# First images made ready in another order, and the last image stored in four pieces

**Trace summary.** The page is one execution under the profiler, slowest core; times in us unless marked ns, Lnnn a source line. Parts: engine busy times, 40 slices in busy tenths (PEclk is TensorE's granted clock), DMA queues, the critical chain, the costliest instruction groups (busy, mean ns, idle before and its releaser), DMA issues.

```text
span 3672.9 us, 167555 instructions
## 1 busy us (share of the span) xinstructions
PE 3608.4 (98%) x67842; PEld 2625.2 (71%) x67842; DVE 3032.9 (83%) x5028; ACT 2940.0 (80%) x5377; POOL 2045.4 (56%) x3334
## 2 busy tenths in 40 slices
PE   5999999999999999999999999999999999999998
PEld 3777777777777777777777777777777777777776
DVE  6888888888888888888888888888888888888876
ACT  6888888888888888888888888888888888888874
POOL 4555555555555555555555555555555555555553
PEclk9999999999999999999999999999999999999999
DMA  4555555555555555555555555555555555555544
GB/s 95 139 144 136 146 144 142 137 145 143 141 138 150 142 137 143 145 143 137 143 146 144 136 145 144 144 134 145 143 145 135 145 142 145 136 146 143 141 126 117
DMA packets 252111, 513.67 MB, mean 140 GB/s; under 512 B 62672, under 2 KB 63120, under 8 KB 251536
## 3 DMA queue, kind: packets, MB, share of 16 engines
q1 hardware_dynamic: 250000, 504.35, 52.4%
q10 hardware_dynamic: 1536, 0.07, 0.0%
HBM read 118.31 MB, written 117.44 MB: 64 GB/s over the span
## 4 chain that ended last, share of the span: by engine, by line
PE 87%; issue 5%; POOL 3%; DVE 2%; ACT 1%; DMA 0%; POOLq 0%; SPq 0%; DVEq 0%; ACTq 0%
PE ps_out L327 18%; PE ps_q L327 16%; PE ps_k L327 16%; PE ps_v L327 14%; PE ps_o L370 13%; PE ps_s L358 10%; POOL sc L724 1%; ACT xn L484 1%; POOL xlo L732 1%; POOL newton L706 1%; DVE part L622 0%; POOL sc L737 0%; PE ps_tot L423 0%; DVE sc L651 0%; DVE pt_f L664 0%
## 5 line engine op out<-in xcount | busy, mean ns | idle before, releaser
L724 POOL TENSOR_TENSOR sc<-sc,mx 128x512 f32<-128x512 f32 x512 | 536.5, 1048 | 876.3 <-DVE mx L658 876.3
L484 ACT ACTIVATE xn<-x_sb,norm_add,norm_mul 112x128 f32<-112x128 f32 x2048 | 1016.7, 599 | 5.0 <-POOL norm_add L717 3.1
L737 POOL TENSOR_TENSOR sc<-sc,rs 128x512 f32<-128x512 f32 x512 | 536.4, 1048 | 421.7 <-DVE rs L678 421.6
L327 PE MATMUL ps_out<-ohi,wo_s 128*112 128x256 f16 x4096 | 720.8, 278 | 3.1 <-DVE x_sb L634 3.1
L646 DVE TENSOR_TENSOR olo<-ps_o,ohi 128x512 f16<-128x512 f32 x512 | 353.8, 691 | 350.0 <-ACT ohi L526 338.8
L511 ACT ACTIVATE sc<-sc 128x512 f32<-128x512 f32 x512 | 323.3, 632 | 396.3 <-POOL sc L724 396.1
L327 PE MATMUL ps_q<-xhi,wqk 112*128 112x512 f16 x2048 | 611.2, 380 | 12.5 <-POOL xlo L732 9.9
L327 PE MATMUL ps_k<-xhi,wqk 112*128 112x512 f16 x2048 | 609.7, 379 | 0.6 <-ACT q_sb L501 0.6
L370 PE MATMUL ps_o<-p_bd,v_sb 128*32 128x128 f32 x16384 | 553.5, 276 | 9.1 <-DMA p_bd<-pt_f 6.6
L327 PE MATMUL ps_v<-wv_s,xhi 112*128 112x224 f16 x4096 | 560.6, 259 | 0.0
L732 POOL TENSOR_TENSOR xlo<-xn,xhi 112x1024 f16<-112x1024 f32 x256 | 547.3, 2138 | 13.1 <-ACT xhi L495 13.1
(11 more groups left out here) (76 smaller groups left out, 5827.6 us busy)
## 6 DMA issues: line engine op xcount, KB each, us to landing
k_bd<-k_cut SPq DMA_DIRECT2D x1024, 128.0 KB
p_bd<-pt_f SPq DMA_DIRECT2D x2048, 64.0 KB, 2.5
x_sb<-in_x SPq DMA_DIRECT2D x256, 448.0 KB, 4.5
out_y<-x_sb SPq DMA_DIRECT2D x256, 448.0 KB, 3.5
k_cut<-in_L_conv_Wq SPq DMA_DIRECT2D x2, 98.0 KB
k_cut<-in_L_conv_Wk SPq DMA_DIRECT2D x2, 98.0 KB
k_cut<-in_L_conv_Wv SPq DMA_DIRECT2D x2, 98.0 KB
pt_f<-in_L_conv_Wo SPq DMA_DIRECT2D x8, 24.5 KB
```

Of the source, the lines that this page charges most:

```text
L327: last = nc.tensor.matmul(dst, w_parts(a, ch), x_parts(c, ch), start=(n == 0), stop=(n == 3 * chunks - 1))
L484: nc.scalar.activation(xn[:, b % 2, :, c4, :, :, nw].rearrange("p r c q -> p q r c"), x_sb[:, b % XBUFS].rearrange("p ch (nh r w) -> p (ch ...
L724: nc.gpsimd.tensor_tensor(rows, rows, mx[:, t % 2].unsqueeze(2).broadcast_to(by_row), ALU.subtract).then_inc(shifted, 1)
L737: nc.gpsimd.tensor_tensor(rows, rows, rs[:, t % 2].unsqueeze(2).broadcast_to(by_row), ALU.mult).then_inc(probs, 1)
```

**Old kernel.**

| what | value |
|---|---|
| time, median of 3 runs | 3675.77 us (3672.93 to 3676.39) |
| the profiled execution's own time | 3674.84 us |
| its span in the trace | 3672.9 us |
| PE busy (matmuls) | 3608.4 us, 98% |
| DVE busy | 3032.9 us, 83% |
| ACT busy | 2940.0 us, 80% |
| POOL busy | 2045.4 us, 56% |
| PE busy from 0 to 40 us | 1.73 us of 40 |
| PE busy from 40 to 59 us | 17.10 us of 19 |
| PE busy from 73 to 200 us | 127.00 us of 127 |
| PE busy from 3634 to 3673 us | 21.50 us of 39 |

**Task.**

```python
def _gn(v, G=16, eps=1e-5):           # v: (batch, C, H, W); groups lie along the last axis
    g = v.reshape(B_, H_, W_, G, C_ // G)
    m, s = mean and variance of g over (1, 2, 4)
    return ((g - m) / jnp.sqrt(s + eps)).reshape(v.shape)

def attention(x, Wq, Wk, Wv, Wo, bo, pos_emb, scale):
    q, k, v = xh @ Wq, xh @ Wk, xh @ Wv       # xh: (batch, 32, 32, 224)
    # windows: for each position in the 8x8 window, 16 windows attend to each other
    sim = jnp.einsum('bmhid,bmhjd->bmhij', q2 * scale, k2) + pos_emb
    o = jnp.einsum('bmhij,bmhjd->bmhid', jax.nn.softmax(sim, axis=-1), v2)
    return o @ Wo + bo                        # and back to (batch, 224, 32, 32)

out = x + attention(_gn(x), ...)
```

**Patch.** The order in which the first images are prepared is changed on four engines, the preparation of the output weights is moved from before step -10 to before step -3, one zero fill goes from DVE to POOL, and the last image's two stores at its end become eight, two after each of its four steps. The steps of the loop keep their operations and their order.

```diff
--- before.py
+++ after.py
@@ -134,6 +134,7 @@
 
 
         x_loaded = [[sem(f"x_loaded{ch}_{s}") for s in range(XBUFS)] for ch in range(CH)]
+        rows_stored = sem("rows_stored")
         y_stored = [[sem(f"y_stored{ch}_{s}") for s in range(XBUFS)] for ch in range(CH)]
         weights_loaded = sem("weights_loaded")
         zeroed = sem("zeroed")
@@ -270,6 +271,14 @@
                              x_sb[:, b % XBUFS, ch]).then_inc(y_stored[ch][b % XBUFS], 16)
 
 
+            def store_rows(g, ch):
+
+                per_step(sp, final, g, 0)
+                c, r0 = slice(ch * CP, ch * CP + CP), (g % 4) * T2
+                sp.dma_start(out[g // 4, c].rearrange("p (nh r) z -> p nh (r z)", nh=NW)[:, :, r0 * WW:(r0 + T2) * WW],
+                             x_sb[:, (B - 1) % XBUFS, ch].rearrange("p (nh y) -> p nh y", nh=NW)[:, :, r0 * WW:(r0 + T2) * WW]
+                             ).then_inc(rows_stored, 16)
+
             def load_weights(dst, src):
                 sp.dma_start(dst, src).then_inc(weights_loaded, 16)
 
@@ -308,12 +317,19 @@
                     for hd in range(HPG):
                         p = slice(hd * DP, hd * DP + DP)
                         sp.dma_start(k_bd[p, h % 2, :, hd % 2, :], k_cut[p, h % 2]).then_inc(k_placed[h % 2], 16)
-                store_y(image_at(t, -STORE_LAG), 0, i)
-                store_y(image_at(t, -STORE_LAG - 1), 1, i)
+                if t - FINAL_LAG >= STEPS - 4:
+                    if is_step(t - FINAL_LAG):
+                        for ch in range(CH):
+                            store_rows(t - FINAL_LAG, ch)
+                if image_at(t, -STORE_LAG) != B - 1:
+                    store_y(image_at(t, -STORE_LAG), 0, i)
+                if image_at(t, -STORE_LAG - 1) != B - 1:
+                    store_y(image_at(t, -STORE_LAG - 1), 1, i)
             rounds(sp, step)
             for ch in range(CH):
                 for s in range(XBUFS):
-                    sp.wait_ge(y_stored[ch][s], 16 * ((B - s + XBUFS - 1) // XBUFS))
+                    sp.wait_ge(y_stored[ch][s], 16 * ((B - 1 - s + XBUFS - 1) // XBUFS))
+            sp.wait_ge(rows_stored, 16 * CH * 4)
 
         @block.tensor
         def _(pe):
@@ -416,7 +432,8 @@
                             lambda a, hg: wo_s[:, a, hg, ch * CP:(ch + 1) * CP],
                             lambda c, hg: o_parts[c][:, g % 2, hg::HG].rearrange("p t (nh nw) c -> p nh t (nw c)", nh=NW), HG)
                     last.then_inc(projected, 1)
-                b = image_at(t, TOT_LEAD)
+
+                b = {-TOT_LEAD + 8: None, -TOT_LEAD + 9: 2}.get(t, image_at(t, TOT_LEAD))
                 if b is not None:
                     per_image(pe, joined, b, i)
                     wait(pe, stats, STAT_OPS * (b - 1) + 1, i, STAT_OPS * XBUFS)
@@ -430,11 +447,15 @@
 
             def weights_split():
                 pe.wait_ge(pads_zeroed, 4)
+                pe.wait_ge(w_hi, 2)
+                pe.wait_ge(w_lo, 2)
+
+            def out_weights_split():
                 pe.wait_ge(w_hi, 3)
                 pe.wait_ge(w_lo, 3)
 
             pe.wait_ge(zeroed, N_ZEROED)
-            rounds(pe, step, before_11=bound_weights, before_4=weights_split)
+            rounds(pe, step, before_11=bound_weights, before_4=weights_split, before_0=out_weights_split)
 
         @block.scalar
         def _(act):
@@ -451,7 +472,7 @@
 
             def weights_split():
                 act.wait_ge(small_loaded, 16 * N_SMALL)
-                act.wait_ge(w_lo, 3)
+                act.wait_ge(w_lo, 2)
                 act.wait_ge(pads_zeroed, 4)
 
             def square(b, ch, i):
@@ -486,6 +507,18 @@
                         x_sb[:, b % XBUFS].rearrange("p ch (nh r w) -> p (ch nh) r w", nh=NW, w=WW)[:, :, :, 2 * grp:2 * grp + 2],
                         ACT.Identity, bias=norm_add[:, b % 2, grp:grp + 1],
                         scale=norm_mul[:, b % 2, grp:grp + 1]).then_inc(normed, 1)
+
+            def normalize_steps(t, n, i):
+
+                at = 4 - NORM_LEAD
+                if t in (at, at + 1):
+                    return
+                if t in (at + 2, at + 3):
+                    of = at + 2 * (t - at - 2) + n
+                    normalize(of, 0, i)
+                    normalize(of, 1, i)
+                else:
+                    normalize(t, n, i)
 
             def step(t, i):
                 h = half_at(t, SPLIT_LEAD)
@@ -499,8 +532,11 @@
                     per_step(act, q_done, u, i)
                     per_step(act, scored, 2 * (h - QBUFS) + 1, i)
                     nc.scalar.activation(q_sb[:, h % QBUFS, hg], ps_qk[0][:, :], ACT.Copy).then_inc(q_kept, 1)
-                square(image_at(t, SUM_LEAD), 0, i)
-                square(image_at(t, SUM_LEAD - 1), 1, i)
+
+                first, second = image_at(t, SUM_LEAD), image_at(t, SUM_LEAD - 1)
+                square(None if first == 2 else first, 0, i)
+                square(2 if second == 2 else None, 0, i)
+                square(second, 1, i)
                 if is_step(u):
                     per_step(act, v_done, u, i)
                     per_step(act, pv_done, u - VBUFS, i)
@@ -509,14 +545,14 @@
                 if is_step(t):
                     per_step(act, shifted, t, i)
                     nc.scalar.activation(sc[:, t % 2], sc[:, t % 2], ACT.Exp).then_inc(exped, 1)
-                normalize(t, 0, i)
+                normalize_steps(t, 0, i)
                 if is_step(u):
                     h, hg = divmod(u, 2)
                     per_step(act, k_done, u, i)
 
                     per_step(act, scored, 2 * (h - 2) + 1, i)
                     nc.scalar.activation(k_cut[:, h % 2, hg], ps_qk[1][:, :], ACT.Copy).then_inc(k_kept, 1)
-                normalize(t, 1, i)
+                normalize_steps(t, 1, i)
                 add_bias(image_at(t, SPLIT_LEAD - 1), 0, i)
                 add_bias(image_at(t, SPLIT_LEAD - 2), 1, i)
                 g = t - PV_LAG
@@ -565,15 +601,24 @@
                 factor(nc.vector.tensor_tensor(out_scale[:, :], unscale[:, 2:3], unscale[:, 3:4], ALU.mult))
                 factor(nc.vector.tensor_scalar(out_scale[:, :], out_scale[:, :], X_SCALE, None, ALU.mult))
                 factors = alpha[:, :].bitcast(F32)
-                for n, (w, parts) in enumerate(((wqk_f[:, :, 0:256], CP), (wqk_f[:, :, 256:512], CP), (wv_f, CP), (wo_f, 128))):
-                    nc.vector.tensor_scalar(w, w, factors[0:parts, n:n + 1], None, ALU.mult).then_inc(w_scaled, 1)
+                nc.vector.tensor_scalar(wqk_f[:, :, 0:256], wqk_f[:, :, 0:256], factors[0:CP, 0:1], None,
+                                        ALU.mult).then_inc(w_scaled, 1)
+                nc.vector.tensor_scalar(wqk_f[:, :, 256:512], wqk_f[:, :, 256:512], factors[0:CP, 1:2], None,
+                                        ALU.mult).then_inc(w_scaled, 1)
+                nc.vector.tensor_scalar(wv_f, wv_f, factors[0:CP, 2:3], None, ALU.mult).then_inc(w_scaled, 1)
+                dve.wait_ge(w_scaled, 3)
+                nc.vector.tensor_copy(wqk[:, 0], wqk_f).then_inc(w_hi, 1)
+                nc.vector.tensor_copy(wv_s[:, 0], wv_f).then_inc(w_hi, 1)
+                dve.wait_ge(w_hi, 2)
+                nc.vector.tensor_tensor(wqk[:, 1], wqk_f, wqk[:, 0], ALU.subtract).then_inc(w_lo, 1)
+                nc.vector.tensor_tensor(wv_s[:, 1], wv_f, wv_s[:, 0], ALU.subtract).then_inc(w_lo, 1)
+
+            def split_out_weights():
+                nc.vector.tensor_scalar(wo_f, wo_f, alpha[:, 3:4].bitcast(F32), None, ALU.mult).then_inc(w_scaled, 1)
                 dve.wait_ge(w_scaled, 4)
-                for hi, full in ((wqk, wqk_f), (wv_s, wv_f), (wo_s, wo_f)):
-                    nc.vector.tensor_copy(hi[:, 0], full).then_inc(w_hi, 1)
-                nc.vector.memset(k_bd[:, 1].rearrange("p b c d -> p (b c d)"), 0.0).then_inc(pads_zeroed, 1)
+                nc.vector.tensor_copy(wo_s[:, 0], wo_f).then_inc(w_hi, 1)
                 dve.wait_ge(w_hi, 3)
-                for parts, full in ((wqk, wqk_f), (wv_s, wv_f), (wo_s, wo_f)):
-                    nc.vector.tensor_tensor(parts[:, 1], full, parts[:, 0], ALU.subtract).then_inc(w_lo, 1)
+                nc.vector.tensor_tensor(wo_s[:, 1], wo_f, wo_s[:, 0], ALU.subtract).then_inc(w_lo, 1)
                 for half in range(2):
                     for t2 in range(T2):
                         nc.vector.tensor_copy(pos_sb[:, half, t2].rearrange("p g h c n -> p g (h c n)"),
@@ -677,12 +722,13 @@
                     per_step(dve, row_sum, t, i)
                     nc.vector.reciprocal(rs[:, t % 2], sm[:, t % 2]).then_inc(inverted, 1)
 
-            rounds(dve, step, before_10=split_weights)
+            rounds(dve, step, before_10=split_weights, before_3=split_out_weights)
 
         @block.gpsimd
         def _(pool):
             nc.gpsimd.memset(p_bd[:].rearrange("p a b c -> p (a b c)"), 0.0).then_inc(pads_zeroed, 1)
```

(19 more changed lines are left out.)

**After the run.** Change in run time: -0.29%.

The changed kernel took 3665.03 us (median of 8 runs, 3660.7 to 3666.32); the kernel before, timed again beside it, took 3675.31 us (8 runs, 3672.93 to 3678.41). The ratio is 0.9971 with a 95% interval of 0.9960 to 0.9982, so the kernel is 0.29% faster. The profiled execution of the changed kernel took 3666.14 us, one of the slower of its eight runs, with a span of 3664.3 us, 8.6 us less than the span before.

What follows compares the result with a forecast made beforehand. TensorE was taken to bound the kernel from about 73 us to the last steps, so only start and end could move: 8.3 us plus 0.5 us, 8.8 us (0.24%), giving 3667.0 us, range 3662.5 to 3671.5.

Steps and rivals of the forecast that it cites:

- the end: After the last sum, 5.6 us go to two whole stores; quarter stores were counted as gaining 0.5 us.
- The main cause: At the start, GpSimd made the second image's factors before the first low part; first projection forecast 11.5 us earlier.
- The square and the weights: At the start, ScalarE idled 7.39 us over a third-image square; output weights and zero fill leave VectorE's path.
- The give-back on ScalarE: Second image's normalization falls wholly among the projections, ScalarE has little slack; about 8.3 of 11.5 us remain.
- The way to a slower kernel: ScalarE's normalization burst delays keys and queries beyond the gain, small pieces slow last transfers: about 3685 us; slower, chance 0.02.

**Why the prediction was right, and which terms were off.**

The forecast was 3667.0 us, faster by 0.24%; measured was 3665.03 us, faster by 0.29%. The direction and the size held. Its terms fared differently, and that their sum of 8.8 us comes so close to the 8.6 us between the two traces is in part luck: a loss that it did not have, 2.76 us to TensorE's clock, stands against 1.4 us more at the end than it counted, 0.9 us that are put to no cause and 0.2 us more at the start.

**The main cause held.** The prediction said that the first images' low part was held back by GpSimd, which made the second image's factors first, and that making the low part first moves the start. With that one order put back and all else as changed, the kernel took 3672.7 us instead of 3665.0 (8.3 of the 10.3 us gained are gone, when each is set against the kernel before as timed beside it), and its first output product started at 83.06 us, as in the kernel before (83.12). The first projection was forecast near 28.6 us and started at 28.66; the first high part was forecast done at about 25.4 us and was done at 25.81. Two more traces with the same start, one with the whole stores and one with twelve more matmuls in a later wait of TensorE, have the first projection at 27.64 and 28.93 us, so to hit it within 0.1 us was luck too.

**The square and the weights count because they feed this order.** The prediction also had ScalarE idle over a square of the third image, and the output weights in VectorE's way. With the third image's square put back ahead of the first image's last normalization, the first projection came 3.16 us later and the kernel took 3667.8 us. With the new order alone, without the weights' part and the new stores, the low part was ready at 27.65 us, but the second image's sums came only at 30.39, and the kernel took 3670.4 us against 3675.1 before. The weights' part alone gave 3672.4 us, which is not clear of no change. Order and weights together, without the new stores, gave 3666.4. The prices of the parts do not add up to the gain, as each was measured with the others in place or with none.

**The give-back on ScalarE held.** The prediction let 8.3 of 11.5 us remain at the third low part, because the second image's normalization now falls wholly among the projections. The trace has 8.54 of 11.43; the two other traces with this start have 10.22 of 12.45 and 8.29 of 11.16. In the changed kernel ScalarE shows no wait from 36.0 us until the third high part is done at 50.38, so its list does set that mark. What the later normalization alone costs was not measured: no run put it back by itself. With GpSimd's old order but the normalization still put off, the projection of the third low part followed the first one after 23.81 us; with the weights' part alone, and the normalization where it was, after 20.68. The 3.13 us between them also hold the moved square, and 0.70 us by which the first step's projections took longer (6.32 against 5.62). The way to a slower kernel that the prediction named, ScalarE's burst holding up more than was won, did not come about.

**What the prediction did not have: TensorE's clock.** The prediction carried the 8.3 us on to the scores as if TensorE's pace could not change. In the changed kernel TensorE did nothing for 2.89 us ahead of the third low part's projection, the granted clock fell to 0.50 (1.2 GHz), and from that projection to the first output product it took 24.51 us where the kernel before took 21.75: 2.76 us lost. The same start with the old stores waited 2.92 us at the same place, kept its clock at 1.00, and took 21.71 us. So the code of the start does not decide it. Of five traces with this wait of 2.7 to 2.9 us, two show the fall and three do not. With the wait filled by matmuls that nobody reads, the clock stayed at 1.00 in the one trace taken, and the median was 3662.1 us. How often the clock falls in the timed runs stays open, and with it how much of the 2.9 us between the medians with and without the filling is the clock's. The Trainium skill, "TensorE: Matmul & The Clock Gate", section "Part 1: The HAM clock gate (the "warmup" mystery)", says that the clock is held down by default and released by activity, and that the point of release varies from run to run because it isn't tied to the kernel's start. It says this of the release; the two falls and three non-falls after nearly equal waits show a like scatter for the fall.

**The term that was mis-sized: the end.** The prediction counted a gain of 0.5 us for storing the last image in four pieces. From the last sum to the end of the span it took 5.57 us before and 3.66 us after, 1.91 us less, and with the whole stores put back 5.62 us again. The medians with and without the pieces differ by 1.4 us (3666.42 against 3665.03), which alone is not clear of noise; the traces show the gain. The prediction feared the runs of 256 bytes too much: the last two pieces landed 2.5 us after their issue, the two whole stores 3.8 us. The pieces did move at a lower rate, in the slices of full flow 108 to 208 GB/s against 201 to 431 for the whole stores, but a quarter of the bytes outweighs that. The Trainium skill, "DMA: Bandwidth & Descriptors", section "Specifications", puts the smallest transfer for full rate at 512 bytes. The lower rate of the pieces agrees.

**What stays open.** Between the first output product and the last sum the changed kernel's trace is 0.91 us shorter than the one before (3583.30 against 3584.21). Over the eight traces of this study this stretch lies between 3582.8 and 3585.5 us, with no order by what was changed, so it is put to no cause. The medians lie 10.3 us apart and the two traces 8.6; with runs of the changed kernel from 3660.7 to 3666.3 us, the forecast gain of 8.8 us agrees with both.

**What to carry to other kernels.**

Look for the operation that releases the first matmul, and for work of a later image that stands ahead of it in an engine's own order: here 15 small GpSimd operations kept a finished operand lying while TensorE waited, and with that order alone put back the kernel took 7.7 us longer, more than any other part was worth. Work that is put off comes due later, so follow the busiest engine's list up to the step where the pipeline is full and count only the gain that is left there. At the end of this kernel, what counted was the bytes that remained after the last sum: storing all but the last piece earlier took 1.9 us off it, even at a lower rate. And before two traces are compared, it is worth knowing how far two traces of the same code lie apart: here the same start put its first projection at 27.64, 28.66 and 28.93 us.

**What the runs showed that was not expected.**

- Five traces waited 2.7 to 2.9 us at the same place of TensorE's list; in two of them the granted clock fell to 0.50 and the next stretch to the first output product took 24.5 us, in three it stayed at 1.00 and took 21.7. A comparison of two traces can hold 2.8 us that is not the change's.
- A GpSimd operation on 112x16 elements took 1.58 us instead of 0.22 with the weights' part alone, and the next two took 0.35 and 0.70, about when VectorE scaled and split the output weights. The long one began at 32.40 us, before the first of these VectorE operations (33.46), and ended about with it, so what held it is not shown. In the changed kernel the same (1.57 us) cost nothing, as ScalarE asked for these factors only at 38.90 us; with the weights' part alone it was on the path, and the first projection came at 37.59 us where 35.8 had been expected.
